# Scatter stage of a two-layer graph network: one-hot blocks two groups further ahead, product copies one step later

## The edit

VectorE makes two one-hot blocks before its loop, and inside the loop, in the place where it made the block of group n, it makes that of group n+2. At the end two blocks too many are made, and VectorE waits for them before it goes on. ScalarE copies the products of group n at step n+2 instead of step n+1, that is, after the turned blocks of group n+2. TensorE's and GpSimd's programs are unchanged.

```diff
+AHEAD = 2
...
-                if 1 in stages:
-                    t, j = stages[1]
+                if AHEAD in stages:
+                    t, j = stages[AHEAD]
                     after(act, b_hr, t, j)
                     if not first(j):
                         act.wait_ge(b_sc[t], 16 * GV * j)
                     for half in range(2):
                         a.copy(B_row[:, t, 2 * half:2 * half + 2, 0:ROW_ONE],
                                two(bank[2 + 2 * (t % 2) + half], ROW_ONE)).then_inc(b_row, 1)
-            run_ticks(act, rows, 2)
+            run_ticks(act, rows, AHEAD + 1)
...
+            def onehot1(s, kl):
+
+                v.tensor_tensor(B_D[:, s, :, :], iota_b[:, :].unsqueeze(1).to_broadcast([P, GV, P]),
+                                per_group(kl, P), ALU.is_equal).then_inc(b_D, 1)
+
...
-                    after(dve, b_DT, s, i, NS)
-                    v.tensor_tensor(B_D[:, s, :, :], iota_b[:, :].unsqueeze(1).to_broadcast([P, GV, P]),
-                                    per_group(kl, P), ALU.is_equal).then_inc(b_D, 1)
+                    after(dve, b_DT, s, i, NS - AHEAD)
+                    onehot1((s + AHEAD) % NS, kl_all[:, ds(i * BODY + (s + AHEAD) * GV, GV)])
...
+            for s in range(AHEAD):
+                onehot1(s, kl_all[:, s * GV:(s + 1) * GV])
             loop(dve, LOOPS, rows)
             ch.end_loop(LOOPS)
 
             dve.wait_ge(b_sent, 1)
+            dve.wait_ge(b_D, LOOPS * NS + AHEAD)
```

## The computation

```python
feat = jnp.concatenate([x[src], edge_weights, x[dst]], axis=1)
h = jax.nn.relu(feat @ W_att1.T + b_att1)
scores = (h @ W_att2.T + b_att2)[:, 0]
m = jax.ops.segment_max(scores, src, num_segments=num_nodes)
...
msg = jax.ops.segment_sum(alpha[:, None] * lin_x[dst], src, num_segments=num_nodes)
```

## Where the time went without the edit

| | |
|---|---|
| median of 3 runs | 7249.3 us |
| time of the profiled execution | 7245.17 us |
| its span in the profile | 7243.4 us |
| mean granted TensorE clock, share of full speed | 0.732 |
| GpSimd busy, whole span | 5011.2 us (69%) |
| GpSimd busy from 3600 to 3800 us | 153.83 of 200 us |
| TensorE matmul busy from 3600 to 3800 us | 131.12 of 200 us |
| VectorE / ScalarE busy from 3600 to 3800 us | 66.33 / 54.99 of 200 us |
| TensorE's granted clock from 3600 to 3800 us | 0.75 |

### Profiler output for the unedited kernel

The page is one execution under the profiler, slowest core; times in us unless marked ns, Lnnn a source line. Parts: engine busy times, 40 slices in busy tenths (PEclk is TensorE's granted clock), DMA queues, the critical chain, the costliest instruction groups (busy, mean ns, idle before and its releaser), DMA issues.

```text
span 7243.4 us, 173163 instructions
## 1 busy us (share of the span) xinstructions
PE 4929.1 (68%) x30075; PEld 3673.2 (51%) x30076; DVE 4663.2 (64%) x20491; ACT 1936.9 (27%) x5173; POOL 5011.2 (69%) x10349
## 2 busy tenths in 40 slices
PE   5544566666744566666666666665888888888885
PEld 2333444444543444444444444444676676766663
DVE  3577788888843563333333333334999999999997
ACT  3100000000000242222222222222555555555552
POOL 0477777777777467777777777776777777777771
PEclk8655555555555687777777777776989989899999
DMA  7233333333432124333333333333333333333332
GB/s 221 75 58 55 57 58 55 57 58 55 74 63 54 43 91 139 107 110 105 102 102 103 102 102 103 101 103 124 95 94 95 95 94 94 95 95 95 94 91 71
DMA packets 1140621, 649.01 MB, mean 90 GB/s; under 512 B 794817, under 2 KB 1044467, under 8 KB 1139700
## 3 DMA queue, kind: packets, MB, share of 16 engines
q1 hardware_dynamic: 1002212, 412.36, 23.5%
q0 software_dynamic: 137728, 233.30, 11.2%
q10 hardware_dynamic: 608, 2.55, 0.1%
HBM read 360.62 MB, written 311.42 MB: 93 GB/s over the span
## 4 chain that ended last, share of the span: by engine, by line
issue 18%; POOL 13%; PE 12%; DVE 9%; DMA 4%; ACT 3%; DVEq 2%; POOLq 1%; ACTq 0%
PE banks L1302 8%; POOL rows_by_src L808 6%; DMA rows_by_src<-ring 4%; DVE wide L1929 2%; PE banks L1348 2%; DVE wide L1934 1%; ACT ring L1008 1%; PE banks L1303 1%; ACT ring L1001 1%; DVE ring L1940 1%; POOL ring L869 1%; DVE ring L1886 1%; PE banks L1290 1%; POOL ring L853 1%; DVEq L155 1%
## 5 line engine op out<-in xcount | busy, mean ns | idle before, releaser
L808 POOL DMA_INDIRECT rows_by_src<-ring x1760 | 1782.2, 1013 | 552.1 <-issue 480.0
L780 POOL DMA_INDIRECT wide<-msg_table,ring x1664 | 1648.5, 991 | 737.2 <-issue 489.1
L1302 PE MATMUL banks<-wide,ring 128*128 x3520 | 1298.1, 498 | 489.2 <-ACT ring L1001 385.3
L1216 PE MATMUL banks<-wide,ring 128*128 x3520 | 860.0, 427 | 529.9 <-DMA wide<-msg_table,ring 313.2
L1302 PEld LDWEIGHTS banks<-wide,ring 128*128 128x128 f32 x3520 | 754.4, 265 | 762.3 <-issue 713.8
L1216 PEld LDWEIGHTS banks<-wide,ring 128*128 128x128 f32 x3520 | 784.4, 328 | 608.9 <-issue 608.1
L1897 DVE COPY ring<-ring 128x4 f32<-128x4 f32 x440 | 80.6, 183 | 1225.4 <-DMA rows_by_src<-ring 1225.2
L1008 ACT COPY ring<-banks 128x416 f32<-128x416 f32 x880 | 402.2, 509 | 1470.9 <-PE banks L1303 1470.9
L1669 DVE TENSOR_TENSOR acc<-acc,banks 128x64 f32 x1760 | 389.3, 221 | 511.8 <-PE banks L1216 297.2
L1348 PE MATMUL banks<-wide,ring 128*128 x5328 | 716.3, 254 | 0.0
L1348 PEld LDWEIGHTS banks<-wide,ring 128*128 128x128 bf16 x5328 | 535.7, 105 | 129.9 <-issue 0.3
(11 more groups left out here) (320 smaller groups left out, 9651.7 us busy)
## 6 DMA issues: line engine op xcount, KB each, us to landing
wide<-rows_by_src SPq DMA_DIRECT2D x1776, 105.0 KB, 2.0
ring<-attr_turned SPq DMA_DIRECT2D x440, 128.0 KB
attr_turned<-ring SPq DMA_DIRECT2D x416, 96.0 KB
rows_by_src<-ring POOLq DMA_INDIRECT x1760
wide<-msg_table,ring POOLq DMA_INDIRECT x1664
msg_table<-ring SPq DMA_DIRECT2D x100, 256.0 KB, 2.0
ring<-attr_by_dst SPq DMA_DIRECT2D x208, 64.0 KB
attr_turned<-ring SPq DMA_DIRECT2D x208, 64.0 KB
```

Source lines behind the costliest of these rows:

```text
L780: g.indirect_dma_start(out=A_g[:, b * GV + u, :], out_offset=None, in_=table[:, :], in_offset=bass.IndirectOffsetOnAxis(ap=A_idx[:, b * GV ...
L808: g.indirect_dma_start(out=rows_d[:, :], out_offset=bass.IndirectOffsetOnAxis(ap=B_pos[:, s, u:u + 1], axis=0), in_=B_row[:, s, u, :], in_ ...
L1216: last = mm(bank[s][:, u * HID:(u + 1) * HID], A_D[:, s, u, :], A_g[:, ds(r[u], 1), :].rearrange("p a k -> p (a k)"), start=True, stop=True)
L1302: mm(b, B_DT[:, t, u, :], qh[:, w, :].rearrange("p a k -> p (a k)"), start=True, stop=False)
```

## Expected

The prediction took GpSimd to bound the scatter stage. From 7249.3 us it took 3 us of GpSimd's waits and added 1 us for the later copy at the start: 7247 us, 8 times in 10 between 7237 and 7259 us.

## On the chip

About level: a run takes 0.44% more time than it did.

The changed kernel takes 7281.0 us (median of 8 runs, 7277.0 to 7282.3) against 7248.0 us for the kernel before in the same comparison (8 runs, 7243.8 to 7255.5). The ratio is 1.0044, 95% interval 1.0033 to 1.0055. It is slower by 33 us, clear of the noise.

A forecast was written before the change was run, and what follows sets the result against it.

The forecast's parts named there:

- GpSimd bounds the scatter stage: Scatter stage: GpSimd issues scatters without a break, so a group costs it 5.26 us, whoever works behind it.
- the looser coupling: Scatter stage: TensorE, less tied to VectorE, should cover the 0.6 us by which the product copy delays a group.
- the later copy: Scatter stage: ScalarE's later product copy delays a group by 0.6 us, covered except about 1 us once at the start.
- The gain of 3 us: Scatter stage: of GpSimd's waits for ScalarE, 16 us exceed ordinary gaps; without the longest wait, some 3 us can be won.
- The rival: Scatter stage: later copies hold GpSimd up 0.6 us in 180 groups, 107 us, giving 7356 us; slower by over 0.2%: 0.10.
- The 12.3 us wait ahead of the first scatter: GpSimd's longest wait for ScalarE, 12 us, probably the scatter stage's start, which the change doesn't shorten.
- the overlap of scatters and one-hots: Scatter stage: a scatter overlapping a one-hot takes 1.46 against 0.97 us; the overlap should stay as it is.
- TensorE's wait for the one-hot: Scatter stage: 313.4 us in 234 waits, off the path; most should vanish or become a wait for the product copy.
- Sum: 7249.3 - 3 + 1 = 7247 us: Whole kernel: 3 us won from GpSimd's waits, about 1 us lost once at the start by the later product copy.
- its probability of 0.10 for a slower kernel: Whole kernel: chance 0.10 of slower by over 0.2%, against 0.80 for within 0.2%.

## Review

### Why the prediction was wrong

**The main cause.** The 33 us are lost in the last stage, whose code the change doesn't touch, because VectorE's code of that stage stands at another place in its program. By the places of the pauses, the change adds four instructions to VectorE's program ahead of the stage. The loop body of the stage handles six groups, one in each of six slots, and VectorE's instruction stream has pauses of 0.1 us in it: one before, two after. One of the two now comes ahead of a scan in the third slot. That scan had started 0.05 us before a GpSimd product on the shared data; now it starts 0.05 us after it and is held until the product ends, 0.59 us instead of 0.22.

That the place is the cause is shown in both directions. The kernel before, with five idle memsets ahead of the stage and nothing of the change, took 7282.8 us against 7251.2 us without them, a loss of 31.6 us. The changed kernel with four instructions fewer early in VectorE's program, which brings the single pause back to its old place in the loop body, took 1.0004 times the kernel before (0.9994 to 1.0013), where the changed kernel took 1.0044 times; with five fewer it took 1.0039 times. How the loss divides is known only roughly. The kernel before with 112 idle memsets also has two pauses in the body, but one stands behind the scan: it had as few scans of over 0.4 us as before (20 against 86 with the five) and its last stage took 2026.2 us, against 2041.3 us with the five and 2012.0 us with none. So about 15 us go with the pause that stands ahead of the scan, and about 14 us with where the pauses fall otherwise. These are single traces; by the medians of all runs it is 20 and 12 us.

**Where the 33 us stand in the trace.** Scans last 25.2 us longer over the stage (106.6 against 131.8 us), and one more pause in each of 73 bodies is 7.3 us. The sum, 32.5 us, is close to the 33.4 us by which the stage grew, but that is chance, since part of it is made up again and waits are added. From the start of one VectorE instruction to the start of the next, all through the stage, the scans take 19.8 us more, the idle time ahead of the one-hots takes 29.7 us more (43.0 against 72.7 us, nearly all of it waits for GpSimd's local indices), and everything else takes 16.1 us less. By slots, the third is 19.6 us longer over all bodies, the sixth 10.7 us and the other four 3.1 us together. How the delay passes from VectorE to GpSimd and back was not followed.

**What was right.** The prediction said that GpSimd bounds the scatter stage and that neither the looser coupling nor the later copy would move its end by more than a few microseconds. The last scatter starts 1.1 us later. The gain of 3 us that it put down to GpSimd's waits was there: the one interval of 4.65 us between two scatters early in the stage is gone, and from the first to the hundred-and-first scatter it takes 132.0 us instead of 135.6. The rival, that copies arriving just in time would hold GpSimd up in 180 groups (107 us), did not happen: GpSimd's waits for ScalarE fell from 70.2 to 32.9 us, all that are left being of gap length. The 12.3 us wait ahead of the first scatter was said to stay, and it did, as 11.9 us that are now put down to VectorE.

**What was wrong and cost little.** The prediction said that the overlap of scatters and one-hots should stay as it is, and so gave it no term. The scatters of the stage take 1789.0 us together against 1782.2, 3 to 4 ns more each. That is the change's doing: the kernel before and its two versions with memsets alone have 1782.2, 1783.5 and 1784.3 us, the four with the whole of it 1788.8 to 1790.1 us, and the one with ScalarE's later copies alone 1789.1 us. Why later copies lengthen the scatters is open. These 7 us eat up the 3 us won. It also expected most of TensorE's wait for the one-hot, 313.4 us, to vanish or change its releaser. It stayed: 293.4 us. VectorE still waits for landings ahead of its positions (1142.5 us against 1202.6), so TensorE probably runs further ahead until it meets the next one-hot; that was not tested. ScalarE's wait did change its releaser, from TensorE to landings (970.5 us).

**The step that failed.** "Sum: 7249.3 - 3 + 1 = 7247 us" has terms for the changed stage alone and takes every other stage as fixed. The range of 7237 to 7259 us was drawn for the changed stage too. What the sum lacked was a term for the stages behind it, and that term measured 33.4 us: four more instructions on VectorE, ahead of a loop in which VectorE is busy 94% of the time, made that loop take 2045.4 us instead of 2012.0. Nothing in the rows that the prediction read points to it, so its probability of 0.10 for a slower kernel was meant for another mechanism.

**The granted clock is not the main cause.** It fell in the last stage, from 0.92 to 0.86 between 6100 and 7000 us. It fell to 0.85 with the five idle memsets too, where nothing of the change is in the kernel, and to 0.87 with the four instructions taken out, where the kernel was as fast as before within 0.13%. Among bodies with the full clock throughout, those of the changed kernel are 0.43 us longer (27.64 against 27.21 us). In each kernel the bodies with a mean granted clock of 0.85 or less are somewhat longer than those with the full clock, by 0.13 us before and 0.20 us after; which of the two brings about the other isn't shown.

**What stays open.** That the pauses depend on how many instructions stand ahead is shown; what they are is not. Fetching of instructions would fit. With VectorE's 236 records of a body numbered from its start, the five traces that have two pauses in a body have them 127 to 129 records apart, and shifts that differ by 128 instructions (123 memsets added to the changed kernel, and five copies taken out of it) gave the same two places. The Trainium skill, page "Runtime: NRT & Kernel Launch", section "Instruction fetch mechanics", says that an engine's instruction memory is refilled in blocks of 256 instructions and calls the crossing "mostly hidden"; the spacing here is half of that, and no run shows that the pause is such a crossing. Nor is it settled why the kernel before, whose second place by this spacing would be record 89, shows no pause there; one instruction earlier, at 90, it is seen. It may lie under a reduction that VectorE is executing, but that was only argued. The last stage of the version with four instructions taken out is 9 us longer in its trace than in that of the kernel before, and that is not explained either.

The held scan reads two tiles in SBUF and ended 0.02 us after GpSimd's product. The Trainium skill, page "SBUF — State Buffer", section "Who interferes with whom", says that a VectorE instruction with two SBUF inputs contends with a GpSimd instruction that reads SBUF, calls the contention for the shared ports an exclusive lock, and says "Issue order, not op shape, decides who blocks." For the scan that starts second the traces agree. For the scan that starts first they show little of it: the product that starts 0.05 us into the scan takes 0.65 us instead of 0.62, not the 0.17 us more that the rest of the scan would make.

### What to carry to other kernels

A change that adds or removes instructions on an engine moves all later code of that engine; before a difference under half a per cent is put down to the change, look at the stages it doesn't touch, and time the kernel before with a few idle instructions of the same number. Where VectorE and GpSimd run side by side, look in the timeline for two instructions that start within a tenth of a microsecond of each other: here their order was an accident that decided 0.4 us each time round. An idle filler costs nothing where its engine would wait anyway, as the 112 here did. When the clock and the time change together, compare loop bodies at either level before the clock is blamed. And a sum of added durations that comes near the measured loss is no proof: here 32.5 us against 33.4 was chance.

### What the runs showed of the hardware

One VectorE instruction more or less, executed once, moved the time of the whole kernel by 0.35% (ratios 1.0039 and 1.0004, each to the kernel before in its own comparison), and with it a pause of 0.1 us moved within a loop of 236 records. And a scan that starts 0.05 us ahead of GpSimd's 0.65 us product takes its usual 0.22 us, while one that starts during the product ends 0.02 us after it: 0.59 us when it starts 0.05 us into it, 0.44 us when it starts 0.20 us into it. Its cost is what is left of the product.
